# Unit 2's query and key rows ahead of the wait for unit 0's maxima on the sync queue

**Trace summary.** The page is one execution under the profiler, slowest core; times in us unless marked ns, Lnnn a source line. Parts: engine busy times, 40 slices in busy tenths (PEclk is TensorE's granted clock), DMA queues, the critical chain, the costliest instruction groups (busy, mean ns, idle before and its releaser), DMA issues.

```text
span 917.8 us, 22092 instructions
## 1 busy us (share of the span) xinstructions
PE 810.0 (88%) x8629; PEld 302.8 (33%) x8629; DVE 752.3 (82%) x1196; ACT 636.7 (69%) x1266; POOL 242.1 (26%) x548
## 2 busy tenths in 40 slices
PE   4269999999999999999999999999999999954960
PEld 2013333333333333343232223322232322344950
DVE  5469978899999998879899998899999899336734
ACT  6027777777777777777678989899988899921311
POOL 4010413201000415222300533333011301004773
PEclk9559999999999999999999999999999999976985
DMA  3654444565555455355313333242322121001313
GB/s 98 186 170 154 133 161 141 157 199 174 171 173 162 142 164 170 125 168 174 100 54 100 109 113 98 65 126 79 93 59 54 54 85 52 28 18 48 52 49 100
DMA packets 69469, 104.67 MB, mean 114 GB/s; under 512 B 15845, under 2 KB 45861, under 8 KB 69365
## 3 DMA queue, kind: packets, MB, share of 16 engines
q1 hardware_dynamic: 62805, 68.31, 25.7%
q10 hardware_dynamic: 5088, 31.92, 10.0%
q0 software_dynamic: 1472, 3.02, 1.5%
HBM read 84.19 MB, written 18.87 MB: 112 GB/s over the span
## 4 chain that ended last, share of the span: by engine, by line
PE 67%; DVE 10%; POOL 6%; DMA 5%; issue 4%; ACT 4%; SPq 3%; ACTq 0%; POOLq 0%; DVEq 0%
PE bank L1286 23%; PE bank L1305 20%; PE bank L1312 11%; PE bank L1266 7%; DVE unit_max L1003 4%; ACT prob_mem L901 3%; POOL prob_mem L791 3%; POOL moe_out L797 2%; DMA maxima_rows<-max_rows 2%; PE bank L1349 2%; PE bank L1239 1%; DVE no_use L999 1%; DVE stats L946 1%; PE bank L1234 1%; DMA k_parts<-prob_mem 1%
## 5 line engine op out<-in xcount | busy, mean ns | idle before, releaser
L901 ACT ACTIVATE prob_mem<-bank 128x512 f32<-128x512 f32 x1024 | 556.6, 597 | 149.3 <-PE bank L1312 124.0
L1266 PE MATMUL bank<-k_rows,q_rows 56*128 56x512 bf16 x1024 | 327.5, 394 | 22.6 <-DMA k_rows<-k_parts 12.3
L1305 PE MATMUL bank<-q_rows,k_rows 59*128 59x512 bf16 x1024 | 333.7, 387 | 12.0 <-DMA k_rows<-k_parts 5.3
L999 DVE CUSTOM_DVE_ANT_1 no_use<-bank,w_moe 128x1024 bf16<-128x1024 f32 x256 | 305.5, 1218 | 37.6 <-PE bank L1266 33.4
L1286 PE MATMUL bank<-prob_mem,v_ring 128*32 128x256 f32 x4096 | 322.2, 388 | 7.7 <-issue 6.6
L1003 DVE TENSOR_REDUCE unit_max<-bank 128x1 f32<-128x1024 f32 x256 | 297.5, 1215 | 19.7 <-PE bank L1266 18.1
L702 POOL CAST max_parts<-unit_max 128x8 bf16<-128x8 f32 x64 | 12.1, 189 | 568.5 <-DVE unit_max L999 321.0
L1305 PEld LDWEIGHTS bank<-q_rows,k_rows 59*128 59x128 bf16 x1024 | 80.8, 93 | 244.0 <-issue 114.7
L1286 PEld LDWEIGHTS bank<-prob_mem,v_ring 128*32 128x32 f32 x4096 | 103.0, 109 | 153.5 <-ACT prob_mem L901 61.8
L1312 PE MATMUL bank<-skew_mem,pick 96*32 96x512 bf16 x1664 | 138.7, 390 | 0.0
L1010 DVE TENSOR_TENSOR bank<-bank,w_moe 128x512 f32<-128x512 f32 x96 | 67.0, 698 | 26.0 <-PE bank L1305 25.8
(11 more groups left out here) (177 smaller groups left out, 525.0 us busy)
## 6 DMA issues: line engine op xcount, KB each, us to landing
w_moe<-bias_rows ACTq DMA_DIRECT2D x31, 960.0 KB, 5.7
q_rows<-q_parts SPq DMA_DIRECT2D x252, 48.0 KB
k_rows<-k_parts SPq DMA_DIRECT2D x126, 96.0 KB
skew_mem<-bias_parts SPq DMA_DIRECT2D x32, 378.0 KB, 4.9
unit_sums<-o_ring SPq DMA_DIRECT2D x63, 128.0 KB, 2.4
w_moe<-in_L_ffn_w_dram SPq DMA_DIRECT2D x16, 256.0 KB, 3.1
q_parts<-prob_mem SPq DMA_DIRECT2D x8, 384.0 KB, 3.1
k_parts<-prob_mem SPq DMA_DIRECT2D x24, 128.0 KB, 2.8
```

Of the source, the lines that this page charges most:

```text
L901: nc.scalar.activation(prob[:, kb, half * N:(half + 1) * N], b_bank(("exp", exp_no(n, kb, half))), ACT.Exp).then_inc(exp_done, 1)
L999: nc.vector.tensor_tensor_reduce(out=no_use[:, qb % 2, :].rearrange("p (k c) -> p k c", k=QB), in0=scores.rearrange("p (k c) -> p k c", k= ...
L1266: return nc.tensor.matmul(sa_slot(QB * m + qb)[:, f, :], q_rows[rows, m % SLOTS, qb * P:(qb + 1) * P], k_rows[rows, m % SLOTS, f * N:(f + ...
L1305: return nc.tensor.matmul(b_bank(("exp", exp_no(n, kb, f))), k_rows[rows, n % SLOTS, kb * P:(kb + 1) * P], q_rows[rows, n % SLOTS, f * N:( ...
```

**Old kernel.**

- time, median of 3 executions: 914.77 us (913.09 to 916.9)
- span of the profiled execution: 917.8 us
- PE (TensorE) busy: 810.0 us, 88%
- DVE (VectorE) busy: 752.3 us, 82%
- ACT (ScalarE) busy: 636.7 us, 69%
- POOL (GpSimd) busy: 242.1 us, 26%
- mean granted TensorE clock: 0.941
- share of PE on the chain that ended last: 67%

**Task.**

```python
x = x + layernorm(attn(layernorm(x), w_in, kernel_offsets, kernel_amplitudes, kernel_sharpness))
x = x + layernorm(ffn(layernorm(x), ...))   # ffn: x + msa(ln1(x)), then x + moe(ln2(x))

# attn, for each batch and head:
logits = einsum('bhld,bhmd->bhlm', q, k) * scale + bias[None]
attn = softmax(logits, axis=-1)
out = einsum('bhlm,bhmd->bhld', attn, v)
# msa: the same without the bias; moe: the expert with the largest gate, gelu MLP
```

**Change tried.** The ten transfers of unit 2's rows are issued ahead of `maxima_of(0)` and not behind it and the skewed bias of unit 1. Nothing else is changed: the same transfers are made, with the same sizes and semaphores.

```diff
             sp.wait_ge(bias_parts_stored, 16 * 4)
             skew_of(sp, 0)
+            rows_of(sp, 2)
             maxima_of(0)
             skew_of(sp, 1)
-            rows_of(sp, 2)
             rows_of(sp, 3)
```

**Predicted.** Before unit 0's softmax pass the kernel was taken as bound by what TensorE waits for, not by work. Starting TensorE some 4.5 us earlier, carried to the end, gave 914.8 - 4.5 = 910.3 us, range 908.2 to 912.8.

**Outcome.** Run time stayed within half a per cent, down by 0.49%.

The change took 911.02 us (median of 9 executions, 907.29 to 912.03), the kernel before 914.77 us (median of 9, 913.09 to 919.3). The ratio is 0.9951 with a 95% interval of 0.9933 to 0.9968, which is 4.5 us faster, between 2.9 and 6.1 us. The difference of the medians is 3.75 us.

What follows compares the result with a forecast made beforehand.

Steps and rivals of the forecast that it cites:

- The main cause: Before unit 0's softmax pass: TensorE idles 5.33 us until unit 2's last key-row transfer, queued behind the maxima; issues take 4.61 us.
- The store keeps its place: Sync queue: row issues put ahead run from 42.44 to 47.05 us, just fitting before the maxima store at 47.31.
- The new last condition: Start of unit 0's softmax pass: TensorE then waits for the maxima loads, issued until 51.83, landing at 53.8 to 54.2 us.
- the term, 2.2 us in the sum that gave 4.5 us: Maxima loads before unit 0's softmax pass: landing taken as about the key rows' 1.8 to 2.3 us.
- The size of the term taken away: Sync queue before unit 0's softmax pass: unit 2's row issues, 52.48 to 57.09, take 4.61 us and move ahead.
- The carry to the end: After the pass starts: TensorE is busy nearly always, so the 4.5 us should stay to the end, giving 910.3 us.
- a clock that rises at the same moment whatever the start: Early in unit 0's softmax pass: the time won is worked at 1.2 GHz, only half is won, 912.5 us; no chance given.
- The row from 66 to 70 us: Profile stretch in unit 0's softmax pass: granted clock 0.50 until this stretch, 1.00 after 70 us.
- The way to the other side: Sync queue: row transfers in flight delay maxima store and loads by over 5 us, time about 916 us; no own chance given.

**Why the prediction was right.**

The forecast was 910.3 us with a range of 908.2 to 912.8, and 911.02 us were measured. The forecast put 0.50 on a gain or loss within 0.5% and 0.47 on a larger gain; with a ratio of 0.9951 the result lies just within 0.5%.

**The main cause.** The last thing that TensorE waited for before pass B, the softmax pass of unit 0, was the query and key rows of unit 2. Their ten issues take 4.6 us on the sync queue and stood behind the store, the wait for its landing and the loads of unit 0's maxima. Ahead of the wait they fill idle time of the queue. Measured from the first cast of unit 0's maxima on GpSimd (L702), pass B began after 7.99 us in place of 12.79 us (13.02 in a second trace of before): 4.80 us, against 4.5 us forecast. With the same ten transfers issued on ScalarE's queue it was 7.57 us, so their place on the sync queue was the cost. TensorE then had no idle time left ahead of pass B, and with the change it has 0.53 us, so the wait is nearly used up. With the rows of unit 3 put ahead of the maxima too it was 11.91 us: unit 2's rows were as early, but the store of the maxima went out 5.6 us late, and the kernel's 913.76 us are not to be told from 914.91 us before (ratio 0.9984, 0.9959 to 1.001).

**The store keeps its place.** The forecast had the row issues end 0.26 us ahead of the moment at which the store was issued before. This step missed, by half a microsecond: the maxima were copied at 45.54 us, the issues lasted to 46.05, and the store went out at 46.09. The issues took 4.81 us in place of 4.61, and both ends of the margin move from run to run. The queue is released by the landing of the bias parts, the maxima by that of a bias table, and in this execution the table had gained more (1.8 us) than the queue (1.2 us). It cost about 0.4 us (7.99 against 7.57 us with the rows on ScalarE's queue).

**The new last condition.** It was forecast as the loads of the maxima, and that is what TensorE now waits for. Their landing was put at 53.8 to 54.2 us, from the end of their issue at 51.83 and the 1.8 to 2.3 us that key rows take; that adds up to 53.6 to 54.1. The time of the key rows also counts from the start of an issue, in the chain of before:

```profile
56.61 1.81 DMA k_rows<-k_parts
```

From the end of that issue (57.09) to the first matmul (58.55) it was 1.46 us. With the change pass B began 1.14 us after the end of the loads' issue (50.84 to 51.98), so the term, 2.2 us in the sum that gave 4.5 us, was too large by 1.1 us. That made good for the late store (0.55 us) and for the store's landing (4.18 us in place of 3.95), and left 4.80 us in place of 4.5. Which wait goes and which takes its place was reasoned rightly; that the number comes so close is in part luck, as these misses cancel.

**The size of the term taken away.** The forecast reckoned with issue time alone. With only five of the ten transfers ahead, the gain to pass B was 1.0 us and not half. The five left behind stood behind unit 1's skewed bias (378 KB), which was still in flight, and pass B began 2.6 us after the last issue; with the bias put behind them it began 1.6 us after it (52.60 + 0.48 to 54.68), and the interval fell from 11.78 to 9.82 us, of which the bias's issue is 0.6. So in part-way orders the transfer ahead in the queue counts beside the issues. In the change itself nothing of unit 2's rows is left behind it.

**The carry to the end.** The forecast was that TensorE is nearly always busy from there on and the gain stays. To the first finished unit the gain is 32.1 - 27.2 = 4.9 us, or 4.5 from the second trace of before, and the ratio of the times gives 4.5 us. From there on the lead is kept: unit 0 is copied out of PSUM 6.65 us earlier in the trace of the change than in the first of before (71.22 against 77.87), and unit 8 6.66 us earlier (178.69 against 185.35), 1.77 us of them from the earlier bias table. The forecast named a clock that rises at the same moment whatever the start as the way to win only half; that would be 2.25 us, and the interval of the measured gain is 2.9 to 6.1 us. In the trace of the change the rise came earlier with the start: at 58.6 to 62.2 us the clock is still 0.50, and in the stretch from 62.4 to 65.1 us it is 1.00. In this order, before and after (columns: stretch, its length, busy time of PE, PEld, DVE, ACT and POOL with instructions, granted clock, DMA share, GB/s):

```profile
62.40:65.10 2.70, 2.54 (x21) 0.77 (x19) 2.23 (x4) 1.90 (x4) 0.00 (x0) 0.50 0.98 355
...
67.30:69.00 1.70, 1.70 (x12) 0.13 (x4) 0.26 (x2) 0.67 (x2) 0.00 (x0) 0.50 0.74 209
69.20:72.00 2.80, 2.80 (x40) 0.88 (x33) 2.80 (x4) 2.17 (x4) 0.00 (x0) 1.00 0.09 26
```

```profile
62.40:65.10 2.70, 2.70 (x38) 1.00 (x36) 2.59 (x4) 1.91 (x4) 0.00 (x0) 1.00 0.55 146
```

The clock is at 2.4 GHz from between 62.2 and 62.4 us, and before from between 69.0 and 69.2 us; that is 10.3 us after pass B began with the change, and 10.5 us before. The row from 66 to 70 us on which the forecast rested gives 0.61, which is this rise. The lag is not fixed. In the second trace of before, with nothing changed, it was 9.0 us (58.09 to between 67.0 and 67.2). In the two runs with half of the rows ahead the rise came at the same time, 65.1 to 65.3 us, for starts at 57.12 and 54.68 us, and 0.8 of 1.96 us were left at the first finished unit. So a single trace can show a gain here as whole or as halved, and only the times show what it is worth. The Trainium skill (TensorE: Matmul & The Clock Gate, Part 1: The HAM clock gate) says the time to the full clock depends on the phase of a free-running monitor and so varies between runs of one kernel; the traces agree, with 9.0 and 10.5 us of pass B at the lower clock in the two traces of before, and 8.0 to 10.5 us over all runs.

**The way to the other side.** The row traffic ahead of the maxima was to hold up the store by over 5 us. The store landed in 4.18 us against 3.95, and in 4.13 in the second trace of before: it did not happen.

**What stays open.** The profiled span fell by 10.4 us, over twice what the times fell. 4.8 us are the change and 1.8 us the bias table that landed earlier, ahead of the change. The copies of the finished units out of PSUM show the rest: apart from three places they keep the same distances in both traces. Some 3.5 us come at unit 30, where TensorE waits 2.2 us for maxima before (4.1 us in the second trace of before) and the clock then falls, and 0.2 us with the change; 1.5 us come near unit 55, with one more stretch at half the clock before; and about 1.0 us goes the other way at unit 11, where the change waits 1.0 us for maxima. Whether the wait at unit 30 comes more often when pass B starts late is not settled: it was in all three traces with a start at 57.99 us or later and in none of five earlier ones, but the medians leave little room for it: with 3.5 us more in most executions of before they would lie some 8 us apart, and the measured difference is 2.9 to 6.1 us.

**What to carry to other kernels.**

When a queue's program has a wait in it, transfers whose inputs are long there belong ahead of the wait, up to the length of the queue's idle time and no further: ten issues filled the idle time and won 4.8 us at the start of the pass, twenty overran it by 5.6 us and gave 3.9 of them back. Idle time in the wait for the store's landing gave 3.65 of these 4.8 us, and an idle queue of another engine 5.2. Read such a gain from an event just ahead of the change in each trace and not from the spans, which differed here by more than twice the gain.

**What the runs showed of the hardware.**

- With a 378 KB transfer directly ahead in the same queue and still in flight, small row transfers came later: 2.6 us from their last issue to the first matmul that needs them, against 1.6 us with that transfer behind them (one trace each). Whether the order in the queue or the load on the DMA engines does it is not shown. The Trainium skill (DMA: Bandwidth & Descriptors, Two DMAs through the same engine are not ordered) says that descriptors of one queue of one DMA engine start in order; this agrees with it.
- The store of 6 KB of maxima took 2.97 to 4.20 us from issue until its loads could go out, where nothing was issued in between. The rows ahead of it do not order these figures: with none there it was 3.97 and 4.15 us before and 4.20 us with the rows on ScalarE's queue, with five 3.87 and 3.64, with ten 4.20. It was fastest, 2.97 us, with twenty ahead. What sets that case apart is the 960 KB load of a bias table on ScalarE's queue: it is issued at the copy of the maxima, within a microsecond ahead of the store, and lands 4.3 to 4.8 us later in the other cases named here, about when the store does; with twenty transfers ahead it was issued at 47.37 and had landed at 53.1, just before the store went out at 53.21. That the table's load holds up the store is likely from this, but no run moved it alone.
- One start of pass B 2.4 us earlier gave no earlier clock rise, another 6.6 us earlier gave one 6.8 us earlier, and two traces of one kernel differ by 1.5 us in the time from the start to the rise (10.5 and 9.0 us). Of a small gain in a stretch at 1.2 GHz, half can be lost again or not.
- From the first to the last copy of a finished unit out of PSUM it is 727.7 us in the trace of before (77.9 to 805.6) and 723.7 us in that of the change (71.2 to 794.9). The 4.0 us between them come at three units of 64 (3.5 us at unit 30, 1.5 near unit 55, 1.0 the other way at unit 11), from single waits for maxima that come back from DRAM and short stretches at half the clock. All other distances between copies agree within 0.1 us, but for 0.2 us right behind unit 30.
